# New issue orders for all five queues of a fused cross-attention and ternary-weight feed-forward kernel

### Which function is being tuned?

```python
# x, ctx: (8, 256, 512) f32; 16 heads of 32; w1 (2048, 512), w2 (512, 2048)
def mha(q, k, v):                       # causal, softmax in f32
    scores = einsum('bhqd,bhkd->bhqk', qh, kh) / sqrt(32)
    scores = where(causal, scores, -10000.0)
    return einsum('bhqk,bhkd->bhqd', softmax(scores), vh)

def bit_linear(x, w, b, dim_in):
    x_norm = x / sqrt(mean(x * x) + 1e-6) * dim_in ** -0.5
    scale = 127.0 / max(abs(x_norm).max(-1), 1e-5)
    x_q = clip(round(x_norm * scale), -128, 127) / scale
    return einsum('bsd,od->bso', x_q, sign(w) * mean(abs(w))) + b

x = x + tanh(g_xattn) * mha(layernorm(x), ctx, ctx)
y = layernorm(x)
x = x + tanh(g_ffn) * bit_linear(gelu(bit_linear(y, w1, b1, 512)), w2, b2, 2048)
```

### What does the change do?

Nearly only the order of the calls in the five lists changes; operations, shapes and buffers stay. The one edit inside a function is a wait in ScalarE's `sum_weights`, since one sum now goes ahead of the sign of the same piece. The diff, cut to the places that the text below speaks of (the lists of TensorE and ScalarE, and the last batches, are changed in the same way):

```diff
# SyncE's queue
+            load_v(0)
             load_x(0)
-            load_v(0)
+            load_x(1)
             load_small()
+            load_v(1)
             load_weights(0)
-            load_x(1)
-            load_v(1)
             turn_qk(0, 0)
             turn_qk(0, 1)
+            load_x(2)
             load_weights(1)
+            load_v(2)
             load_weights(2)
-            load_x(2)
             turn_qk(1, 0)
-            load_v(2)
             turn_qk(1, 1)
             load_weights(3)
             load_weights(4)
             load_weights(5)
-            place_b1()
             load_weights(6)
             turn_qk(2, 0)
             load_v(3)
+            load_weights(7)
             load_x(3)
             turn_qk(2, 1)
-            load_weights(7)
+            place_b1()
             load_v(4)
...
# GpSimd
             make_src()
+            make_consts()
             norm1(0)
-            make_consts()
             norm1(1)
             clear()
...
# ScalarE
             def sum_weights(piece):
...
+                act.wait_ge(w_loaded[at], 16 * (piece // WB + 1))
...
# TensorE, loop over n = 3 to 6
+                turn_y(f, 0)
                 turn_dq(f)
-                turn_y(f, 0)
                 up(f, 0)
                 turn_y(f, 1)
                 up(f, 1)
+                turn_max(n)
                 up(f, 2)
                 up(f, 3)
-                turn_max(n)
...
# VectorE, start
-            norm1(1)
             row_max(0, 0)
             row_max(0, 1)
+            norm1(1)
...
             row_max(1, 1)
             k_largest_all(2)
+            row_max(1, 2)
+            q_low(2)
+            row_max(1, 3)
...
# VectorE, loop over n = 3 to 6
                 row_max(n, 7)
+                split_max(n)
+                scale_exp(n + 1)
                 y_stats(n - 1)
-                split_max(n)
                 y_centre(n - 1)
                 spread_max(n)
+                row_max(n + 1, 0)
                 largest_h(f, 0, 0)
...
```

More of the change, by code:

```diff
@@ L607, in _ @@
             add_residual(0, 2)
+            mask_probs(1, 1)
+            mask_probs(1, 2)
             add_residual(0, 3)
-            mask_probs(1, 1)
+            mask_probs(1, 3)
             gain_of_y(0)
-            mask_probs(1, 2)
-            mask_probs(1, 3)
-            norm1(3)
             mask_probs(1, 4)
             mask_probs(1, 5)
+            mask_probs(1, 6)
+            split_dq(0)
+            mask_probs(1, 7)
             add_residual(1, 0)
-            split_dq(0)
-            mask_probs(1, 6)
-            mask_probs(1, 7)
             add_residual(1, 1)
-            add_b2(0)
[L622 to L626, removed]
+            norm1(3)
+            add_residual(1, 2)
+            copy_v(2)
+            add_residual(1, 3)
+            rms_gain(0, 0)
+            add_b2(0)
             mask_probs(2, 0)
@@ L629, in _ @@
             mask_probs(2, 1)
+            gain_of_y(1)
+            norm1(4)
+            rms_back(0, 0)
             mask_probs(2, 2)
-            rms_back(0, 0)
             mask_probs(2, 3)
@@ L662, in _ @@
                 mask_probs(n, 3)
+                mask_probs(n, 4)
+                round_h(f, 0)
+                add_residual(n, 0)
+                mask_probs(n, 5)
+                rms_gain(f, 1)
+                rms_limit(f, 1)
                 rms_back(f, 0)
-                mask_probs(n, 4)
+                mask_probs(n, 6)
+                rms_back(f, 1)
+                round_h(f, 1)
+                mask_probs(n, 7)
                 split_dq(n - 1)
[L666 to L672, removed]
                 add_residual(n, 1)
                 add_residual(n, 2)
-                rms_back(f, 1)
                 add_residual(n, 3)
@@ L679, in _ @@
             copy_v(7)
+            rms_gain(5, 0)
+            mask_probs(7, 0)
+            rms_limit(5, 0)
             gain_of_y(6)
-            rms_gain(5, 0)
-            rms_limit(5, 0)
-            mask_probs(7, 0)
             mask_probs(7, 1)
-            round_h(5, 0)
             mask_probs(7, 2)
             mask_probs(7, 3)
-            rms_gain(5, 1)
             mask_probs(7, 4)
+            mask_probs(7, 5)
+            split_dq(6)
+            round_h(5, 0)
+            mask_probs(7, 6)
             rms_back(5, 0)
-            split_dq(6)
-            mask_probs(7, 5)
-            mask_probs(7, 6)
             mask_probs(7, 7)
-            rms_limit(5, 1)
+            add_b2(6)
             add_residual(7, 0)
             add_residual(7, 1)
+            rms_gain(5, 1)
             add_residual(7, 2)
             add_residual(7, 3)
+            rms_limit(5, 1)
+            gain_of_y(7)
             rms_back(5, 1)
             round_h(5, 1)
-            add_b2(6)
-            gain_of_y(7)
             split_dq(7)
@@ L841, in _ @@
             keep_oT(0, 1)
+            q_high(2)
             exp(0, 4)
-            k_high(2)
[L844 to L848, removed]
+            keep_oT(0, 2)
+            keep_oT(0, 3)
+            exp(0, 5)
+            sign_weights(3)
+            exp(0, 6)
+            k_high(2)
+            sign_weights(4)
             keep_oT(0, 4)
-            sign_weights(3)
+            keep_oT(0, 5)
             exp(0, 7)
-            keep_oT(0, 5)
+            sum_weights(3)
+            exp(1, 0)
             keep_oT(0, 6)
-            sum_weights(3)
             keep_oT(0, 7)
-            sign_weights(4)
-            exp(1, 0)
+            exp(1, 1)
             sign_weights(5)
-            exp(1, 1)
             exp(1, 2)
+            exp(1, 3)
             keep_oT(1, 0)
-            exp(1, 3)
+            exp(1, 4)
             keep_oT(1, 1)
-            exp(1, 4)
+            exp(1, 5)
+            sign_weights(6)
             keep_oT(1, 2)
-            exp(1, 5)
+            exp(1, 6)
             keep_oT(1, 3)
-            exp(1, 6)
-            sum_weights(4)
             keep_oT(1, 4)
             exp(1, 7)
+            sum_weights(4)
             keep_oT(1, 5)
+            sign_weights(7)
+            keep_oT(1, 6)
             sum_weights(5)
-            keep_oT(1, 6)
-            sign_weights(6)
             keep_oT(1, 7)
@@ L930, in _ @@
                 exp(n, 0)
+                exp(n, 1)
+                keep_oT(n, 0)
+                exp(n, 2)
                 square(f, 1, 0)
[L932 to L935, removed]
+                exp(n, 3)
                 keep_oT(n, 1)
-                exp(n, 3)
                 exp(n, 4)
                 keep_oT(n, 2)
+                exp(n, 5)
+                square(f, 1, 1)
                 keep_oT(n, 3)
-                exp(n, 5)
+                exp(n, 6)
+                keep_oT(n, 4)
+                if n + 2 < B:
+                    q_high(n + 2)
+                keep_oT(n, 5)
+                exp(n, 7)
                 if n + 2 < B:
                     k_high(n + 2)
[L944 to L949, removed]
                 keep_oT(n, 6)
@@ L1211, in _ @@
             shifted(0, 0)
+            shifted(0, 1)
+            times_v(0, 0)
+            shifted(0, 2)
             scores(1, 0)
-            shifted(0, 1)
+            shifted(0, 3)
             scores(1, 1)
-            shifted(0, 2)
-            times_v(0, 0)
-            shifted(0, 3)
+            times_v(0, 1)
             scores(1, 2)
-            times_v(0, 1)
             shifted(0, 4)
@@ L1223, in _ @@
             scores(1, 3)
+            times_v(0, 3)
             shifted(0, 5)
-            times_v(0, 3)
+            turn_back(0, 1)
             scores(1, 4)
             shifted(0, 6)
-            turn_back(0, 1)
             scores(1, 5)
+            scores(1, 6)
+            turn_back(0, 2)
             times_v(0, 4)
-            turn_back(0, 2)
-            scores(1, 6)
             shifted(0, 7)
+            scores(1, 7)
+            times_v(0, 5)
             turn_back(0, 3)
-            times_v(0, 5)
+            turn_max(1)
@@ L1236, in _ @@
             times_v(0, 6)
-            scores(1, 7)
+            shifted(1, 0)
             times_v(0, 7)
+            shifted(1, 1)
             turn_back(0, 4)
             turn_back(0, 5)
-            turn_max(1)
-            shifted(1, 0)
             turn_back(0, 6)
+            scores(2, 0)
             turn_back(0, 7)
-            scores(2, 0)
             total_mag(0)
-            shifted(1, 1)
+            shifted(1, 2)
             times_v(1, 0)
             scores(2, 1)
-            shifted(1, 2)
@@ L1251, in _ @@
             shifted(1, 3)
             times_v(1, 1)
+            shifted(1, 4)
             turn_back(1, 0)
-            shifted(1, 4)
+            shifted(1, 5)
             times_v(1, 2)
-            shifted(1, 5)
+            turn_back(1, 1)
+            scores(2, 2)
+            shifted(1, 6)
             times_v(1, 3)
[L1258 to L1262, removed]
             times_v(1, 4)
             shifted(1, 7)
+            turn_back(1, 2)
@@ L1265, in _ @@
+            scores(2, 3)
```

(191 more changed lines are left out.)

178 lines of the change are left out of this document (72 added, 106 removed).

### What did one profiled run look like?

One profiled execution on the slowest core, in us unless ns is written; L12 is line 12 of the kernel. 1 busy time (PEld: TensorE's weight loads), 2 busy tenths in 40 slices (PEclk: granted clock), 3 DMA queues, 4 the chain that ended last, 5 costly groups with the idle time before them and its releaser, 6 DMA issues.

```text
span 345.8 us, 6053 instructions
## 1 busy us (share of the span) xinstructions
PE 287.4 (83%) x1983; PEld 161.9 (47%) x1996; DVE 271.4 (78%) x518; ACT 240.9 (70%) x348; POOL 210.3 (61%) x383
## 2 busy tenths in 40 slices
PE   0037697289997989999899989998999989999994
PEld 0024354155544654565456534654466535644341
DVE  4689769299999899988998899879866773488441
ACT  1827679459996787886778677786774687668820
POOL 8070236237526882889378946786478935876880
PEclk9999999789998999999999999999999999999999
DMA  4999999992296349742994099508912403041646
GB/s 163 299 184 337 206 271 216 209 246 97 64 220 84 63 92 238 128 94 44 218 196 93 10 183 193 135 31 168 168 34 60 91 2 63 0 123 42 101 80 174
DMA packets 112623, 46.84 MB, mean 135 GB/s; under 512 B 103761, under 2 KB 103761, under 8 KB 112081
## 3 DMA queue, kind: packets, MB, share of 16 engines
q1 hardware_dynamic: 112592, 46.46, 62.8%
HBM read 17.05 MB, written 4.19 MB: 61 GB/s over the span
## 4 chain that ended last, share of the span: by engine, by line
DVE 35%; PE 29%; issue 9%; POOL 9%; SPq 8%; DMA 7%; ACT 3%; POOLq 0%; DVEq 0%; ACTq 0%
PE ps_q L1090 8%; DVE neg_max L1537 7%; PE ps_f L1178 6%; SPq L338 6%; DMA v_in<-in_ctx 4%; DVE amax_h L1627 4%; PE ps_s L1075 3%; PE ps_f L1159 3%; DVE bn_y L1578 2%; DVE k_src L1527 2%; PE ps_f L1104 2%; DVE q_src L1483 2%; DVE bn_q L1461 2%; ACT pT L816 2%; POOL pT L574 2%
## 5 line engine op out<-in xcount | busy, mean ns | idle before, releaser
L816 ACT ACTIVATE pT<-ps_s,exp_scale 128x768 f32<-128x768 f32 x64 | 57.6, 900 | 34.1 <-PE ps_s L1076 33.5
L574 POOL TENSOR_SCALAR_AFFINE_SELECT pT<-pT 128x256 f32<-128x256 f32 x128 | 51.8, 431 | 45.2 <-ACT pT L816 43.1
L1537 DVE TENSOR_REDUCE neg_max<-ps_s 128x6 f32<-128x768 f32 x64 | 60.6, 951 | 16.4 <-PE ps_s L1052 16.3
L1159 PE MATMUL ps_f<-w_sign,yT 128*128 128x512 f16 x256 | 65.8, 379 | 4.9 <-ACT yT L776 3.5
L1090 PE MATMUL ps_q<-pT,v_aug 128*64 128x256 f32 (+1 forms) x512 | 56.4, 347 | 2.5 <-POOL pT L574 2.3
L798 ACT ACTIVATE h<-ps_f,dq_y 128x512 f32<-128x512 f32 x64 | 43.4, 686 | 19.1 <-PE ps_f L1161 16.2
L1047 PE MATMUL ps_s<-k_stack,q_stack 96*128 96x128 f16 x128 | 30.3, 236 | 23.9 <-DMA k_stack<-k_src 12.6
L1178 PE MATMUL ps_f<-w_sign,hT 128*128 128x512 f16 x192 | 44.7, 379 | 0.0
L1090 PEld LDWEIGHTS ps_q<-pT,v_aug 128*64 128x64 f32 x512 | 32.2, 140 | 24.0 <-issue 10.5
L1627 DVE TENSOR_REDUCE amax_h<-h 128x1 f32<-128x1024 f32 x32 | 38.0, 1211 | 2.7 <-ACT h L798 2.6
L1052 PE MATMUL ps_s<-mask,ident_b 128*128 128x256 bf16 x128 | 38.5, 301 | 0.0
(11 more groups left out here) (128 smaller groups left out, 568.1 us busy)
## 6 DMA issues: line engine op xcount, KB each, us to landing
x_in<-in_x SPq DMA_DIRECT2D x8, 512.0 KB, 4.4
v_in<-in_ctx SPq DMA_DIRECT2D x8, 512.0 KB, 5.0
out_y<-y_out SPq DMA_DIRECT2D x16, 256.0 KB, 2.3
h<-in_w1T SPq DMA_DIRECT2D x2, 1024.0 KB, 7.7
h<-in_w2T SPq DMA_DIRECT2D x2, 1024.0 KB, 9.6
h_int<-in_w1T SPq DMA_DIRECT2D x1, 1024.0 KB, 8.0
hT<-in_w1T SPq DMA_DIRECT2D x1, 1024.0 KB, 6.1
h_int<-in_w2T SPq DMA_DIRECT2D x1, 1024.0 KB, 9.5
```

Source lines behind the costliest of these rows:

```text
L574: last = pool.affine_select(out=diag, in_=diag, pattern=[[0, 2], [1, P]], compare_op=ALU.is_ge, fill=0.0, base=0, channel_multiplier=-1)
L816: act.activation(pT[p % 4][:], ps_s[0][:, :, 0:CAUSAL], ACT.Exp, scale=exp_scale[n % 2][:]).then_inc(exp_done, 1)
L1159: pe.matmul(ps_f[k % 2][:, :], yT[:, c, t, :], w1_sign[:, c, cols], start=c == 0, stop=False)
L1537: dve.tensor_reduce(neg_max[:, :, 2 * p:2 * p + 2].rearrange("p s h -> p h s"), bank[:, :, 0:CAUSAL].rearrange("p h (s k) -> p h s k", k=P ...
```

### What were the times without the change?

| | before |
|---|---|
| time, median of 3 | 345.35 us |
| profiled execution, time and span | 347.89 us, 345.8 us |
| PE busy | 287.4 us (83%) |
| DVE busy | 271.4 us (78%) |
| ACT busy | 240.9 us (70%) |
| POOL busy | 210.3 us (61%) |
| 15 to 50 us: PE busy, DMA share | 22.07 of 35 us, 1.05 |
| 50 to 90 us: PE busy, DMA share | 27.90 of 40 us, 0.79 |
| 90 to 130 us: PE busy, DMA share | 36.46 of 40 us, 0.60 |
| 302 to 345.8 us: PE busy | 37.72 of 43.8 us |

### Faster or slower?

About level: a run takes 0.46% less time than it did.

| | before | after |
|---|---|---|
| time, median of 20 | 347.01 us (344.96 to 348.76) | 345.53 us (343.96 to 347.02) |
| ratio after / before | | 0.9954 (95%: 0.9933 to 0.9974) |
| span of the profiled execution | 345.8 us | 344.2 us |

The kernel became faster by 0.46%, which is inside the predicted range (334.5 to 347 us) and well under the predicted gain of about 1.4%. The 345.35 us that the forecast started from was the median of three executions; over 20 it is 347.01 us. Executions over 1.5% slower than the fastest of their kernel are left out of all ratios and medians here.

A forecast was written before the change was run, and what follows sets the result against it. With no operation removed, only waits could go: start 2, batch 2's transposes 2 and loop 1.6 us sum to 5.6 us. About 4.9 was kept, as gains may run into the DMA engines: 340.5 us, range 334.5 to 347.

The forecast's parts named there:

- The start's 2 us: Start: first row maxima go ahead of batch 2's normalisation, freeing about 3 us of VectorE; 2 us counted, DMA engines being full.
- Batch 2's transposes: SyncE's queue ahead of the loop: b1 moved behind them and q's low part earlier save 2 of VectorE's 6.2 us idle.
- The loop's 1.6 us: Loop: splitting the maxima ahead of y's statistics meets a 1.1 us wait; 0.4 us a round, 1.6 us in four.
- The end, counted as 0: Last batches: they hold little for the change, 0 us.
- The strongest way to the other side: Weights and b1 delay batches 2 and 3, loop gets a 0.7 us wait: about 349 us; slower by over 1%: 0.14.

### Why the prediction missed

**Main cause of the outcome.** The change gained in one place, the loop over batches 3 to 6, where VectorE's last stretch of a round became 0.93 us shorter, and gave a part of it back at the end; the start and batch 2's transposes, which were to bring 4 of the 5.6 us that the forecast added up, brought nothing. With the new loop alone, and the old lists elsewhere, the kernel took 343.29 us against 346.58 of before (ratio 0.9913, 0.9878 to 0.9948); the whole change has 0.9954. The forecast was 340.5 us by 2 us of the start, 2 us of batch 2's transposes and 1.6 us of the loop. In the trace everything up to the loop, with both of these 2 us, gave 0, the loop 2.8 and the end -1.1 us. By the time the new start may even cost: with the new loop and the new start, but the old end, the kernel took 344.96 us, in the mean 1.4 us more (95%: 0.3 to 2.5) than with the new loop alone. That the time lies inside the range all the same is luck: the range reaches up to 347 us, which is the time before, and the loop, counted too low, covered for terms that didn't come.

**The start's 2 us, from a normalisation of 4.26 us ahead of the first row maxima: the step held, its effect didn't arrive.** The normalisation did fall to 0.99 us, batch 0's last row maximum ended at 32.9 us instead of 35.1, and its first exp started at 36.48 us instead of 37.90. But its last exp started at 61.48 us instead of 56.15: the loss lies between the two. Between the scores of batch 0 and its first exps TensorE had little to do: in 3.40 us from 31.1 us on it was busy for 1.01 us, and then its granted clock fell to half (1.2 GHz) for 17.1 us. The groups of eight products of the probabilities with v show it, in the kernel before and in the changed one:

```profile
42.51 1.55 PE L1090 MATMUL ps_q<-pT,v_aug 128*64 128x256 f32 x8
45.34 0.87 PE L1090 MATMUL ps_q<-pT,v_aug 128*64 128x256 f32 x8
```

```profile
46.23 1.55 PE L1091 MATMUL ps_q<-pT,v_aug 128*64 128x256 f32 x8
...
52.35 0.87 PE L1091 MATMUL ps_q<-pT,v_aug 128*64 128x256 f32 x8
```

The kernel before so reached its full pace, for these products, some 6 us sooner than the changed kernel did. With 49 idle products put into those holes, batch 0's last exp started at 58.30 us instead of 61.48, and batch 2's first row maximum at 65.69 instead of 68.78 us: so by this one trace about 3 us of the loss is due to the half clock, or 2 to 3 us beside the other traces of the same start. By the Trainium skill, page "TensorE: Matmul & The Clock Gate", Part 1, the halved clock is the default and activity releases it; the traces agree, as filling the holes kept the clock at 0.90 of full over the same 17.1 us. That kernel took 344.36 us (ratio 0.9930) and not 2 to 3 us less than the changed one; its loop was 2.1 us longer, with a hole of 2.1 us in TensorE's work and then 3.4 us at half clock from 134.6 us on.

The clock isn't all of it. Even with the holes filled, 22.95 us lie between the starts of batch 0's first and last exp, against 18.25 us in the kernel before. The new list of ScalarE has four passes over weights between the two, of 1.9 us each (at 37.28, 41.84, 54.49 and 59.16 us in the changed kernel), where the old one has one (at 54.34 us). No run put these passes back, so what they cost is open. Nor was the slow pace longer in sum in the changed kernel (48.2 us up to the loop, with the first 31.1 us, against 54.7 with the first 44.5), as the kernel before had 6.8 us of it from 65.0 us on and 3.4 us from 106.0 us on, and the changed one none there.

**Batch 2's transposes, 2 us for b1 moved out of their way: wrong cause.** The prediction read the 5.70 us of b1's issue in front of the transposes as their delay. The queue was not what they waited for: they reuse the buffers of batch 0 and wait for its last shifted scores, whose last product ended at 54.49 us in the kernel before and at 59.46 us in the changed one; the transposes began 0.03 us later in both, at 54.52 and 59.49 us. The queue's issue in front of them had ended 0.75 us sooner in the kernel before and 11.0 us sooner in the changed one:

```profile
53.23 0.54 SPq L326 DMA_DIRECT2D h_int<-in_w2T  x1
```

```profile
47.12 1.33 SPq L326 DMA_DIRECT2D h_int<-in_w2T  x1
```

With b1 put back alone the kernel took 345.65 us, against 345.53 of the changed one, and the transposes began at 58.10 us instead of 59.49. They do issue faster (2.61 us for q instead of 7.97), but so they did with b1 put back (3.14 us), so that this isn't b1's doing; and as batch 0's slower pace makes them begin 5 us later, the first row maximum of batch 2 gained only 0.58 us, less than it varies from trace to trace (66.7 to 69.4 us in four traces with the old lists ahead of the loop, 68.0 to 69.0 us in four with the new ones).

**The loop's 1.6 us by an earlier split of the maxima: right sign, wrong mechanism, and little more than half of the 2.8 us that the loop gained.** The prediction took it that only waits can go, as no operation is removed; here operations became shorter. The split ahead of the statistics of y, with the maxima turned two products earlier, changed nothing alone in the kernel before (ratio 1.0006, a round of 36.20 us instead of 36.07). What shortened the round is its last stretch on VectorE. Before:

```profile
194.76 0.96 DVE L1537 TENSOR_REDUCE neg_max<-ps_s 128x6 f32<-128x768 f32 x1 [1.09 <-PE ps_s L1052]
...
197.82 2.29 DVE L1483 TENSOR_TENSOR q_src<-xn,q_src 128x512 f16<-128x512 f32 x2
...
200.61 1.88 DVE L1527 SCALAR_TENSOR_TENSOR k_src<-v_in,k_scale,k_src 128x512 f16<-128x512 f32 x2
202.41 0.95 DVE L1537 TENSOR_REDUCE neg_max<-ps_s 128x6 f32<-128x768 f32 x1
```

```profile
196.59 2.98 POOL L585 TENSOR_TENSOR x_mid<-x_in,att 128x256 f32<-128x256 f32 x3
```

After, in the changed kernel:

```profile
193.50 0.96 DVE L1538 TENSOR_REDUCE neg_max<-ps_s 128x6 f32<-128x768 f32 x1 [0.96 <-PE ps_s L1053]
...
196.51 1.41 DVE L1528 SCALAR_TENSOR_TENSOR k_src<-v_in,k_scale,k_src 128x512 f16<-128x512 f32 x2
197.84 1.28 DVE L1484 TENSOR_TENSOR q_src<-xn,q_src 128x512 f16<-128x512 f32 x2
199.05 0.68 DVE L1611 TENSOR_SCALAR dq_y<-lim_y,w_scale 128x2 f32<-128x2 f32 x1
...
200.22 0.95 DVE L1538 TENSOR_REDUCE neg_max<-ps_s 128x6 f32<-128x768 f32 x1
```

```profile
198.55 2.56 POOL L585 TENSOR_TENSOR x_mid<-x_in,att 128x256 f32<-128x256 f32 x3
```

From the end of the seventh row maximum to the start of the eighth it is 202.41 - 195.72 = 6.69 us before and 200.22 - 194.46 = 5.76 us after: 0.93 us less, and the round fell by 36.07 - 35.15 = 0.92 us. The four low parts of q and k, which read two tensors each, ran beside GpSimd's residual sums before (4.17 us) and hardly after (2.69 us); a small scaling and the first step of the split, which the prediction gave no price, now stand beside GpSimd instead and took 0.68 us in place of about 0.22, and 1.03 in place of 0.17. With the low part of q made twice in the new loop, a round with whole clock rose from 34.45 to 36.54 us, by the 2.1 us that VectorE's operations there took longer in sum, so VectorE's time there counts in full, and the same operation took 0.68 us alone and 1.21 to 1.26 us beside the residual. By the Trainium skill, page "SBUF — State Buffer", section "Who interferes with whom", a VectorE instruction with two SBUF inputs contends with a GpSimd instruction that reads SBUF; the trace agrees, with those 0.68 and 1.26 us. By the durations, the low parts became 1.48 us shorter and the small scaling, new in this stretch, put 0.68 us in, which makes 0.80 of the 0.93 us. No run shows this split by itself: the one that put back GpSimd's old loop order alone (ratio 1.0314) broke the match with the other lists at another place.

**The end, counted as 0: it costs 1.1 us.** From batch 5's first gelu to the last output it is 69.1 us in every trace with the old lists behind the loop and 70.2 us in every one with the new ones. The changed kernel with the old end took 344.96 us (ratio 0.9960, 0.9936 to 0.9983), which the times can't tell from 0.9954. On the same chip, the kernel with the new end, and b1 in its old place, took 0.8 us more in the mean than this one (95%: 0.0 to 1.6). Which of the five new lists costs it was not taken apart.

**The strongest way to the other side** was a start held up by batch 2's weights and a loop with a new wait. The start was held up, but in part by the clock, and nothing shows the weights to be a cause; the loop's waits hardly changed, and it became faster.

### What carries over to other kernels?

An order that makes the other engines faster opens holes on TensorE, and behind a hole the clock can halve; read the granted clock of the stretch before counting such a gain (2 to 3 us of the start were lost to it here). A long issue ahead of a transfer delays it only if the queue is what the transfer waits for: look for idle time of the queue between the two. In a loop, measure the one stretch that sets the round from its last wait to the next start, and compare durations of the same operation with and without GpSimd beside it (0.68 against 1.26 us).

### What did the runs show of the hardware that was not expected?

- Small operations pay too for running beside GpSimd: the scaling of two columns took 0.68 us at 199.05 us in the changed kernel, and 0.22 us in the run with the low part of q made twice, where GpSimd was idle beside it. Keeping one operation away from GpSimd moved the cost to another.
- A hole of 2.1 us in TensorE's work (131.76 to 133.86 us) was followed by 3.4 us at half clock in the run with the filled start, and its loop took about 2 us more than that of the changed kernel.
- One engine's list alone can turn a gain of 0.5% into a loss of 3.1%: GpSimd's old loop order within the new lists made TensorE wait 1.93 us for the first masked probabilities of a round.
